# Inverting the second batch's softmax denominators in two halves and loading attention results into two sets of buffers

**Trace summary.** How to read it: one execution, slowest core, us unless ns; L and a number is a source line. 1 busy time by engine, 2 the same in 40 slices (tenths; PEclk the granted TensorE clock), 3 DMA queues, 4 the chain that set the end, 5 groups by cost and what they waited for, 6 DMA issues and landing times.

```text
span 444.0 us, 8300 instructions
## 1 busy us (share of the span) xinstructions
PE 372.8 (84%) x2540; PEld 151.7 (34%) x2540; DVE 340.5 (77%) x1171; ACT 302.9 (68%) x440; POOL 174.4 (39%) x285
## 2 busy tenths in 40 slices
PE   1796899988599998998999988989968884898993
PEld 0352534532122222222222222222322353676662
DVE  5637476887499999989999999999162454997996
ACT  2465343376378888887788788888738791669990
POOL 6632998016626226136253271361553400211011
PEclk9999899968699999999999999999978996999998
DMA  7453222300000001000033010030130023110111
GB/s 268 167 194 132 67 79 76 132 1 21 6 1 27 25 2 49 3 26 27 0 108 134 1 33 32 24 121 1 36 111 1 24 62 92 50 48 1 48 49 47
DMA packets 23630, 25.80 MB, mean 58 GB/s; under 512 B 5114, under 2 KB 18785, under 8 KB 23458
## 3 DMA queue, kind: packets, MB, share of 16 engines
q1 hardware_dynamic: 22736, 25.01, 17.1%
q10 hardware_dynamic: 850, 0.27, 0.3%
HBM read 12.05 MB, written 6.42 MB: 42 GB/s over the span
## 4 chain that ended last, share of the span: by engine, by line
PE 57%; DVE 18%; issue 9%; ACT 7%; DMA 5%; POOL 3%; SPq 1%; DVEq 0%; ACTq 0%; POOLq 0%
PE ps L1428 16%; PE ps L1479 13%; DVE junk L1085 10%; PE ps L1342 5%; PE ps L1496 5%; PE ps L1455 4%; PE ps L1357 4%; PE ps L1570 3%; PE ps L1581 3%; DVE mpart L1085 2%; DMA stq<-r_scr 2%; DMA ctx_t<-in_ctx 1%; ACT probs L911 1%; PE ps L1330 1%; POOL w2t L689 1%
## 5 line engine op out<-in xcount | busy, mean ns | idle before, releaser
L1085 DVE CUSTOM_DVE_ANT_0 junk<-ps,window 128x512 bf16<-128x512 f32 (+3 forms) x448 | 219.7, 544 | 31.1 <-PE ps L1428 28.5
L911 ACT ACTIVATE probs<-ps,scales 128x1024 f32<-128x1024 f32 (+4 forms) x224 | 186.6, 882 | 52.4 <-PE ps L1496 51.4
L1428 PE MATMUL ps<-stk,stq 64*128 64x512 f16 (+3 forms) x448 | 121.0, 336 | 24.5 <-DVE mpart L1085 18.4
L742 POOL TENSOR_SCALAR_AFFINE_SELECT probs<-probs 128x256 f32<-128x256 f32 (+3 forms) x160 | 58.3, 369 | 142.1 <-ACT probs L911 140.4
L1496 PE MATMUL ps<-stq,stk 64*128 64x512 f16 (+4 forms) x448 | 99.0, 336 | 3.9 <-ACT probs L911 3.8
L1479 PE MATMUL ps<-probs,vst 128*17 128x512 f32 (+5 forms) x896 | 94.2, 494 | 0.0
L1428 PEld LDWEIGHTS ps<-stk,stq 64*128 64x128 f16 x448 | 35.5, 94 | 155.6 <-DVE mpart L1085 143.0
L1085 DVE DVE_READ_ACCUMULATOR2_ANT mpart<- 128x1 f32 x448 | 37.1, 83 | 0.2 <-issue 0.2
L1342 PE MATMUL ps<-xkT,wqk 128*128 128x512 f32 x64 | 33.4, 653 | 2.4 <-ACT xkT L785 2.1
L1570 PE MATMUL ps<-vst,fcT 128*128 128x512 f16 x128 | 32.4, 379 | 2.8 <-ACT stk L925 1.7
L1455 PE MATMUL ps<-wpr,stq 128*128 128x256 f32 x64 | 21.0, 479 | 13.0 <-DVE stq L1133 7.5
(11 more groups left out here) (183 smaller groups left out, 406.2 us busy)
## 6 DMA issues: line engine op xcount, KB each, us to landing
y_scr<-ystage SPq DMA_DIRECT2D x16, 256.0 KB, 2.0
stq<-parts SPq DMA_DIRECT2D x24, 128.0 KB, 2.1
stk<-parts SPq DMA_DIRECT2D x24, 128.0 KB, 2.1
stq<-y_scr SPq DMA_DIRECT2D x8, 256.0 KB
stq<-r_scr SPq DMA_DIRECT2D x8, 256.0 KB
out<-stk SPq DMA_DIRECT2D x8, 256.0 KB, 2.2
x_a<-in_x SPq DMA_DIRECT2D x3, 512.0 KB, 3.6
wT<-in_x SPq DMA_DIRECT2D x2, 512.0 KB, 5.4
```

The source lines that it names most:

```text
L742: pool.affine_select(out=part, in_=part, compare_op=ALU.is_ge, fill=0.0, base=tok + a + MEM - P * j, pattern=[[0, 2], [1, dw]], channel_mu ...
L911: act.activation(probs[(NS * g + s) % PB][0:rows, 2 * k:2 * k + 2, 0:w], SC[k][0:rows, :, 0:w], ACT.Exp, scale=scales[0:rows, 3:4]).then_i ...
L1085: dve.tensor_tensor_reduce(junk[local % MXB][:, 0:w], MX[local % MXB][:, 0:w], window[:, start:start + w], 1.0 / SHIFT, LOWEST, ALU.add, A ...
L1428: pe.matmul(MX[local % MXB][:, 0:w], stq[rows, G, h // 2, qi * P:(qi + 1) * P], stk[rows, G, h // 2, key:key + w], start=True, stop=True). ...
```

**Starting point.**

| What | Value |
|---|---|
| Median of 3 runs | 444.22 us (441.81 to 445.17) |
| Profiled execution: its own time | 445.92 us |
| Profiled execution: span | 444.0 us, mean granted TensorE clock 0.954 |
| TensorE matmul busy | 372.8 us (84%) |
| VectorE busy | 340.5 us (77%) |
| ScalarE busy | 302.9 us (68%) |
| GpSimd busy | 174.4 us (39%) |
| Chain that ended last | TensorE 57%, VectorE 18%, issue 9%, ScalarE 7%, DMA 5%, GpSimd 3% |

**Reference program.**

```python
def _L0_xattn_ref(_layernorm(x), ext_mem, W_attn, b_attn, W_proj, b_proj):
    q, k, v = heads(x @ W_attn + b_attn)            # 16 heads of 16
    k, v = concat(mem_k, k), concat(mem_k, v)       # memory: 77 keys
    att = softmax(where(full_mask, q @ k.T / sqrt(16), -inf))
    return (att @ v) @ W_proj + b_proj

def _L0_ffn_ref(_layernorm(x), W_fc, ln_w, ln_b, W_proj):
    h = einsum('btd,hd->bth', x, absmean(W_fc))     # 1024 hidden, weights -1, 0, 1
    h = layernorm(gelu(h), ln_w, ln_b)
    return einsum('bth,dh->btd', h, absmean(W_proj))

x = x + xattn(layernorm(x)); x = x + ffn(layernorm(x))
```

**Change tried.** The sums of batch 1 are loaded, inverted and stored in two halves of the tokens: the first half within slot 7, after the store of its first 512 tokens, the second after the last store. Chunk 2 is loaded within slot 7 too. Loaded results and spread denominators have two buffers each, with a semaphore each, and chunks 0 and 1 are both loaded in slot 6. Fold, projections, norm and some additions of `c2` in slot 7 stand one step earlier. VectorE multiplies chunks 0 and 1 together; the second addition of each token tile is a function of its own, placed later in two cases. Buffers of the sums with `c2` move.

```diff
--- before.py
+++ after.py
@@ -119,11 +119,11 @@
 ROWS_AT = (0, UA + 2)
 ITEMS = HG * NU + 2
 SPLIT_AT = UA + 1
-FOLD_AT = 1
-PROJECT_AT = ((2, 3, 4, 5), (6, 7, 11, 12))
-DEVIATIONS_AT = 7
-TURN_AT = 9
-WITH_C2_AT = {3: ((0, 0), (0, 1)), 5: ((1, 0),), 6: ((1, 1),), 8: ((2, 0),), 9: ((2, 1),), 10: ((3, 0),), 11: ((3, 1),)}
+FOLD_AT = 0
+PROJECT_AT = ((1, 2, 3, 4), (5, 6, 10, 11))
+DEVIATIONS_AT = 6
+TURN_AT = 8
+WITH_C2_AT = {1: ((0, 0),), 2: ((0, 1),), 5: ((1, 0),), 6: ((1, 1),), 8: ((2, 0),), 9: ((2, 1),), 10: ((3, 0),), 11: ((3, 1),)}
 BEHIND = 3
 BIAS_AT = next(s for s in range(CEND[0] + 1, NS) if DIAG[s])
 EVERY = 2
@@ -231,7 +231,9 @@
         off = sb("off", [P, TT])
         rs = sb("rs", [P, TT])
 
-        parts = [sb(f"parts{i}", [P, NP, CH], F16) for i in range(2 * KD)]
+        parts_all = sb("parts", [P, 2 * KD, NP, CH], F16)
+        parts = [parts_all[:, m, :, :] for m in range(2 * KD)]
+        parts_words = parts_all[:, :, :, :].rearrange("p m a t -> p (m a t)").bitcast(F32)
         ctx_t = sb("ctx_t", [MEM, B, D])
         ctx_p = sb("ctx_p", [P, NP, B * KD, MEM], F16)
         ctx_max = sb("ctx_max", [MEM, 1])
@@ -250,15 +252,15 @@
             a, b = shape
             return words[:, first:first + a * b].rearrange("p (a b) -> p a b", b=b)
 
-        yraw = room(stq_words, 0, (KD, CH))
+        loaded = wqk[:, :, :, :].rearrange("p k m n -> p (k m n)")
+        yraw = [room(stq_words, 0, (KD, CH)), room(loaded, 0, (KD, CH))]
         ynT = [room(stq_words, at * KD * CH, (KD, CH)) for at in (1, 6)]
-        rwide = room(stq_words, 2 * KD * CH, (KD, CH))
+        rwide = [room(stq_words, 2 * KD * CH, (KD, CH)), room(parts_words, 0, (KD, CH))]
         xkT_words = xkT[:, :, :].rearrange("p k s -> p (k s)")
         xb = [x_a[:, :, :], room(xkT_words, 0, (TT, D)), room(xkT_words, TT * D, (TT, D)), room(stq_words, 3 * KD * CH, (TT, D))]
-        with_c2 = [[parts[2 * n + pair][:, :, :].rearrange("p a t -> p (a t)").bitcast(F32).rearrange("p (i d) -> p i d", d=D)
-                    for pair in range(2)] for n in range(2)]
-        for n in range(2, NC):
-            rows = room(stq_words, (2 + n) * TT * D, (TT, D))
+        with_c2 = []
+        for rows in (room(parts_words, TT * D, (TT, D)), fold[:, :, :], room(stq_words, 4 * TT * D, (TT, D)),
+                     room(stq_words, 5 * TT * D, (TT, D))):
             with_c2.append([rows[:, 2 * pair:2 * pair + 2, :] for pair in range(2)])
         o_t = room(stk_words, 0, (TT, D))
         split = vst[0][:, :, :, :].rearrange("p j h d -> p (j h d)")[:, 0:2 * KD * CH].bitcast(F16)\
@@ -316,7 +318,7 @@
         pv_done = sem("pv_done")
         y_ready, y_st = sems("y_ready", CB), sems("y_st", CB)
 
-        c_ld, x3_ld, xb_ready = sem("c_ld"), sem("x3_ld"), sem("xb_ready")
+        c_ld, x3_ld, xb_ready = sems("c_ld", 2), sem("x3_ld"), sem("xb_ready")
         den_ld, rden_ready, rden_st, ynT_ready = sem("den_ld"), sem("rden_ready"), sem("rden_st"), sem("ynT_ready")
         pj_full, x2_ready, dve_x, x2c_ready = sem("pj_full"), sem("x2_ready"), sem("dve_x"), sem("x2c_ready")
         c2_added, warmed = sem("c2_added"), sem("warmed")
@@ -501,26 +503,27 @@
             values_of = heads[:, :, 0:HD, :].rearrange("b (k h) r (c t) -> b c k h r t", k=KD, c=CB)
             wide_of = r_scr.rearrange("b (k h o) (c t) -> b c k h o t", k=KD, o=1, c=CB)
 
-            def invert(b):
-
-                sp.dma_start(den[b][:, :], heads[b, :, HD, :].rearrange("h (x t) -> h x t", t=P)).then_inc(den_ld, 16)
-                sp.wait_ge(rden_ready, b + 1)
-                sp.dma_start(r_scr[b].rearrange("h (x t) -> (h x) t", t=P), rden[b][:, :]).then_inc(rden_st, 16)
-                sp.wait_ge(rden_st, 16 * b + 16)
+            def invert(b, half=None):
+
+                rows, first, last = (P, 0, T) if half is None else (P // 2, half * CH, (half + 1) * CH)
+                at = slice(0, P) if half is None else slice(half * rows, (half + 1) * rows)
+                done = 1 if half is None else half + 2
+                sp.dma_start(den[b][at, :], heads[b, :, HD, first:last].rearrange("h (x t) -> h x t", t=P)).then_inc(den_ld, 16)
+                sp.wait_ge(rden_ready, done)
+                sp.dma_start(r_scr[b][:, first:last].rearrange("h (x t) -> h x t", t=P), rden[b][at, :]).then_inc(rden_st, 16)
+                sp.wait_ge(rden_st, 16 * done)
 
             def load_chunk(n):
-                if not_first(n):
-                    sp.wait_ge(ynT_ready, n)
+                if n >= 2:
+                    sp.wait_ge(ynT_ready, n - 1)
                 for k in range(KD):
-                    sp.dma_start(yraw[:, k, :], values_of[n // CB, n % CB, k]).then_inc(c_ld, 16)
-                    sp.dma_start(rwide[:, k, :], wide_of[n // CB, n % CB, k].to_broadcast([NH // KD, HD, CH]))\
-                        .then_inc(c_ld, 16)
+                    sp.dma_start(yraw[n % 2][:, k, :], values_of[n // CB, n % CB, k]).then_inc(c_ld[n % 2], 16)
+                    sp.dma_start(rwide[n % 2][:, k, :], wide_of[n // CB, n % CB, k].to_broadcast([NH // KD, HD, CH]))\
+                        .then_inc(c_ld[n % 2], 16)
 
             def slot(g):
                 more = g < NG - 1
                 place_max_rows(1, g, g)
-                if not more:
-                    load_chunk(1)
                 if g == GB:
                     for n in range(NC):
                         sp.dma_start(xb[n], x_ch[n]).then_inc(x3_ld, 16)
@@ -530,10 +533,15 @@
                     invert(0)
                 if g == GB + 2:
                     load_chunk(0)
+                    load_chunk(1)
                 sp.wait_ge(y_ready[0], PRIME + g + 1)
                 sp.dma_start(y_scr[g // GB, g % GB, :, 0:CH], ystage[0][:, :]).then_inc(y_st[0], 16)
                 if more:
                     place_max_rows(0, g + 1, g)
+                else:
+                    sp.wait_ge(y_st[0], DMA_PRIME + 16 * NG)
+                    invert(1, 0)
+                    load_chunk(2)
                 sp.wait_ge(y_ready[1], PRIME + g + 1)
                 sp.dma_start(y_scr[g // GB, g % GB, :, CH:T], ystage[1][:, :]).then_inc(y_st[1], 16)
 
@@ -541,17 +549,16 @@
                 slot(g)
 
 
-            for c in range(CB):
-                sp.wait_ge(y_st[c], DMA_PRIME + 16 * NG)
-            invert(1)
+            sp.wait_ge(y_st[1], DMA_PRIME + 16 * NG)
+            invert(1, 1)
+            load_chunk(3)
+
             def store(n):
                 for pair in range(TT // 2):
                     tiles = slice(2 * pair, 2 * pair + 2)
                     sp.wait_ge(o_ready, TT * n + 2 * pair + 2)
                     sp.dma_start(out_ch[n][:, tiles, :], o_t[:, tiles, :]).then_inc(o_st, 16)
 
-            for n in range(CB, NC):
-                load_chunk(n)
             for n in range(NC):
                 store(n)
             sp.wait_ge(o_st, DMA_PRIME + 32 * NC)
@@ -1105,9 +1112,10 @@
                 dve.tensor_tensor(mparts[:, :, :, 1, :], heads_max, mparts[:, :, :, 0, :], ALU.subtract)\
                     .then_inc(mp_ready, 1)
 
-            def invert(b):
-                dve.wait_ge(den_ld, 16 * b + 16)
-                dve.reciprocal(rden[b][:, :], den[b][:, :]).then_inc(rden_ready, 1)
+            def invert(b, half=None):
+                at = slice(0, P) if half is None else slice(half * P // 2, (half + 1) * P // 2)
+                dve.wait_ge(den_ld, 16 * (1 if half is None else half + 2))
+                dve.reciprocal(rden[b][at, :], den[b][at, :]).then_inc(rden_ready, 1)
 
             def max_pass(G):
                 for nu in range(NU):
@@ -1127,20 +1135,24 @@
 
             def multiply(n):
 
-                dve.wait_ge(c_ld, 16 * 2 * KD * (n + 1))
+                dve.wait_ge(c_ld[n % 2], 16 * 2 * KD * (n // 2 + 1))
                 if n >= 2:
                     dve.wait_ge(pj_full, 2 * (n - 1))
-                dve.tensor_tensor(ynT[n % 2], yraw, rwide, ALU.mult).then_inc(ynT_ready, 1)
+                dve.tensor_tensor(ynT[n % 2], yraw[n % 2], rwide[n % 2], ALU.mult).then_inc(ynT_ready, 1)
 
             def tokens(n, pair):
 
                 tiles = slice(2 * pair, 2 * pair + 2)
-                bank = fc_bank(n, pair).rearrange("p (t d) -> p t d", d=D)
                 dve.wait_ge(xb_ready, n + 1)
                 dve.wait_ge(pj_full, 2 * n + pair + 1)
                 dve.wait_ge(c2_added, 2 * n + pair + 1)
-                dve.tensor_tensor(xb[n][:, tiles, :], bank, xb[n][:, tiles, :], ALU.add).then_inc(x2_ready, 1)
-                dve.tensor_tensor(with_c2[n][pair], bank, with_c2[n][pair], ALU.add).then_inc(x2c_ready, 1)
+                dve.tensor_tensor(xb[n][:, tiles, :], fc_bank(n, pair).rearrange("p (t d) -> p t d", d=D),
+                                  xb[n][:, tiles, :], ALU.add).then_inc(x2_ready, 1)
+
+            def tokens_c2(n, pair):
+
+                dve.tensor_tensor(with_c2[n][pair], fc_bank(n, pair).rearrange("p (t d) -> p t d", d=D),
```

(19 more changed lines are left out.)

**Estimate beforehand.** TensorE was taken as the engine the others follow, stopped twice by loads. Gains of 4.27, 7.55, 1.0 and 1.3 us sum to 14.1, less 1.5 lost: net 12.6, so 444.2 becomes 431.6 us, range 427.5 to 437.5.

**Effect.** New time over old: 0.9682, so faster.

The changed kernel took 429.79 us (429.62 to 430.00) against 443.56 us for the kernel before on the same chip: a ratio of 0.9682, with a 95% interval of 0.9656 to 0.9708. It is 3.2% faster, or 13.8 us. The span of the profiled execution fell from 444.0 to 428.3 us, and the mean granted TensorE clock rose from 0.954 to 0.98.

The account below looks back on a forecast made before the run.

Parts of the forecast that it names:

- The two stops: TensorE waits for loads ahead of chunk 1's projection in slot 7 and chunk 2's behind the attention; gains 4.27 and 7.55 us.
- The chain that the forecast gave for chunk 2: First half of denominators known at about 327 us; store, load, inversion and loads end before 350 us, taking away 7.55 us.
- The slower matmuls behind each stop: Projection matmuls after the stops in slot 7 and behind the attention run slower; gains counted at 1.0 and 1.3 us.
- The loss that was set against it: Chunk 3's load and multiply late for projection 3, plus GELUs and additions met sooner; 1.5 us lost.
- The feared side: Slot 6 loads delay slot 7's rows, half inversion blocks low parts; 447 us; chance 0.02 of over 1% slower.

**Why the prediction was right.**

The forecast was 431.6 us, in a range of 427.5 to 437.5 us; the kernel takes 429.8 us. The gain was forecast at 12.6 us and is 13.8. The mechanism held; that the sum came so near is in part luck, as gains that were too small stood against losses that were too small and had another cause than the one named.

**Main cause.** TensorE takes its instructions in order, and it stood still twice at a projection whose attention results and denominators were still being loaded: 4.27 us within the last slot of the attention and 7.55 us behind the attention. The change starts both loads early enough, and both stops are gone. Undone by itself, the early load of chunk 1 brought back 8.0 us, and the inversion by halves with the early load of chunk 2 brought back 9.5 us (each with about 2 us of noise). The two add up to more than the 13.8 us of the change: with both undone, and the old steps in the last slot, the kernel took 446.1 us, slower than the kernel before by 0.5%. So nothing else in the change carries the gain, and what is left of it costs 2.3 us.

**The two stops, as stated.** The prediction took 4.27 and 7.55 us off. Both sizes hold. With the steps of the last slot at their old places and chunk 1 loaded early, TensorE came from chunk 0's first projected tile to chunk 1's in 8.18 us, against 12.52 us before: 4.34 us less. Between the last copy of attention results and the start of projection 2 the changed kernel gained another 7.62 us. The chain that the forecast gave for chunk 2 (store at about 327 us, then load, inversion and loads before 350 us) came out as store at 327.85 us, load at 331.45, store of the inverse at 334.62, last load issued at 338.48, and the multiply at 350.50 us without a wait for a load.

**The slower matmuls behind each stop: right in kind, too small in size.** The prediction counted 1.0 and 1.3 us, for the projection's matmuls alone. In slot 7 the score and value matmuls behind the stop ran at half the clock too: from chunk 1's first projected tile to its second, the same work took 4.78 us at a granted clock of 0.50, which is 1.2 GHz, and 2.58 us at 1.00, which is 2.4 GHz, once the stop was gone. That is 2.2 us, not 1.0. For projection 2 the estimate compared with four times 1.06 us; sixteen matmuls in a row take 3.69 us, so its gain is 1.85 us, not 1.3. Filling the stop ahead of projection 2 in the kernel before with 28 unused matmuls shows the cause: projection 2 fell from 5.54 to 3.69 us, and the kernel became 0.5% faster with more work in it. The Trainium skill, "TensorE: Matmul & The Clock Gate", section "What's actually happening", says that a gate lets TensorE run at 1.2 GHz or at 2.4 GHz depending on how busy it has been of late; the trace agrees, with 0.50 and 1.00 as the two levels of the rows.

**Projection 3: a gain that was not in the sum.** It fell from 5.38 to 3.69 us, since its clock had been low (0.50 from 387 to 389 us) and is not any more. This is not shown to hang on the stops: with the inversion put back in one piece the stop of 6.92 us returned and projection 3 still took 3.69 us. What lowered the clock there in the profiled execution of before stays open. As that execution took 2.4 us more than the median, these 1.69 us may be missing from the timed gain of 13.8 us.

**The loss that was set against it: about the right size, another cause.** The prediction took off 1.5 us, above all since chunk 3's load and multiply might come late for projection 3, which is wanted sooner. They did not: the multiply of chunk 3 began at 369.00 us without a wait for its load, and TensorE's wait ahead of projection 3 fell from 1.19 to 0.69 us. The traces show some 2 us of losses elsewhere.

- 0.80 us at the start of the last slot, which the prediction had at nothing. There a subtraction on GpSimd prepares the negated row maxima of the scores. It takes 0.22 us in every earlier slot, but 1.07 us in the last slot of each kernel that multiplies chunks 0 and 1 back to back, beside the second of these multiplies on VectorE (312.74 to 313.96 us), and TensorE waits for it. First the kernel before, then the changed one:

```profile
313.22 0.22 POOL L635 TENSOR_TENSOR mparts<-negm,mparts 128x16 f16<-128x16 f32 x1
...
312.97 1.07 POOL L642 TENSOR_TENSOR mparts<-negm,mparts 128x16 f16<-128x16 f32 x1
...
314.19 0.22 PE L1456 MATMUL ps<-identt,mparts 128*32 128x128 f16 x1 [0.80 <-POOL mparts L642]
```

- 0.47 us between the end of projection 2 and the start of projection 3. TensorE waited 0.80 us for VectorE's second addition of chunk 2, which had not held it up before. This does not come from splitting the additions, whose order in chunk 2 is the old one: the kernel before waits 0.7 us at this place as soon as its stop is filled and projection 2 takes 3.69 us. The faster projection ends ahead of the additions.

```profile
363.45 1.02 PE L1590 MATMUL ps<-vst,fcT 128*128 128x512 f16 x4 [0.80 <-DVE stq L1154]
```

- 0.83 us behind projection 3, 0.43 us of them a wait for the same addition of chunk 3.

This makes the account of the last slot: 5.84 us ahead at its last copy, from 4.27 us of the stop, 2.2 us of faster matmuls and 0.25 us of a lead at its start, less the 0.80 us (5.92 us, to within 0.1).

The postponed second addition of chunk 1 costs something only with the old steps, when TensorE waits 1.34 us for it. With the earlier steps that wait is gone, yet the span is the same (428.3 and 428.2 us). TensorE's waits for ScalarE's exponentials are 2.8 instead of 2.1 us, and the changed kernel's execution was already 0.5 us later at the start of the slot. So the steps by themselves bring nothing that can be measured, as the prediction had it by leaving them out.

**The feared side** did not come. Eight loads in slot 6 did not hold up slot 7: the multiplies of chunks 0 and 1 ran back to back from 311.60 us, and the store of slot 6's first half was issued at 296.38 us, 296.64 before. The half inversion waited 0.86 us for its load.

**How a stop of 4.58 us costs 7.6 us.** Two kernels with the old steps differ only by chunk 1's late load, and their profiled executions by 7.9 us. All of it is there when chunk 1's third tile is projected, and rows give it: 0.45 us that one was later before the stop, 4.66 us for the stop, 2.20 us up to the second tile and 0.59 us for that tile, whose four matmuls took 1.72 instead of 1.13 us.

**Not settled.** The low clock in projection 3, and the 2.3 us that the rest of the change costs. Not tried either is a simpler change. The old load of chunk 1 was first issued at 319.20 us, though the multiply that freed its buffer ended at 313.08 us, since SyncE, which takes its instructions in order, had other transfers to issue first. By an estimate from the 9.6 us that it took (319.20 to 328.84 us), a load issued at 313.1 us would have landed at about 322.7 us, ahead of TensorE's need at 325.90 us, with one buffer.

**What to carry to other kernels.**

When an in-order engine waits for a load in the middle of its work, ask what the load itself waits for: here its place among the transfers of its queue, a single buffer, and a part of the data that was not needed yet. Taking away a long wait of TensorE was worth more than its length here, since the work just behind it ran at half the clock; count all matmuls in the low stretch, not those of one line. Then ask what the slow stretch had covered: at full clock the projections ended ahead of VectorE's additions, and part of the gain turned into new waits. Moving instructions to earlier steps made a stop longer (4.58 to 6.73 us) when the load was late, and changed the time beyond the noise in neither case, so the load is the thing to move first.

**What the runs showed of the hardware.**

More work can make the kernel faster: 28 matmuls with unused results, put into a wait of 7.5 us, took 6.21 us, kept the granted clock at 1.00 and saved 2.2 us of 444. In the empty wait of the kernel before the granted clock was 0.80 on the mean, and 0.50 in the 2.0 us behind it. A much shorter gap can be followed by a low clock too, but not always: after 1.19 us of waiting ahead of projection 3, the sixteen matmuls took 5.38 us in the kernel before and 3.69 us in the kernel with the whole inversion.

A short instruction can be held up by its neighbour on another engine: GpSimd's subtraction of 128x16 elements took 0.22 us in fourteen of fifteen cases of the changed kernel, and 1.07 us beside a 128x1024 multiply on VectorE.
